# A graph-attention kernel with the step orders and PSUM banks of all its engines laid out anew

## What was changed

All five lists get a new order, and the steps of TensorE other banks. Every engine's work stays what it was, but for a few steps that change between two engines that can both do them (W, A, LNXb). No function is touched. On TensorE the first five steps were B, T, B, T, B with the transposes of graph 1 behind them; now they are B, B, T, T, B, and the G steps of graph 0 stand ahead of and between the transposes of graph 1. In SYNC_ORDER the first weight parts are loaded ahead of graph 1's input.

```diff
 TENSOR_ORDER = (
-    (0, 0, "B", 0), (1, 0, "T", 0, 0), (2, 0, "B", 1), (3, 0, "T", 0, 1), (4, 0, "B", 2), (5, 1, "T", 0, 0),
-    (6, 1, "T", 0, 1), (7, 0, "G", 0, 0), (1, 0, "G", 0, 1), (3, 0, "G", 0, 2), (0, 0, "H", 0, 0), (2, 0, "H", 0, 1),
-    (4, 1, "G", 0, 0), (7, 0, "U", 0, 0), (1, 0, "U", 0, 1), (3, 1, "G", 0, 1), (5, 1, "G", 0, 2), (6, 0, "X", 0, 0),
-    (0, 0, "X", 0, 1), (2, 1, "H", 0, 0), (7, 1, "H", 0, 1), (1, 1, "U", 0, 0), (4, 0, "T", 1, 0), (3, 0, "T", 1, 1),
...
-    (6, 3, "S", 8), (0, 3, "S", 9), (3, 2, "P", 11), (7, 3, "O", 0), (4, 3, "S", 10), (1, 3, "P", 5), (6, 2, "O", 2),
-    (3, 3, "P", 6), (2, 3, "P", 7), (5, 3, "S", 11), (0, 2, "Y", 0), (6, 3, "P", 8), (1, 3, "O", 1), (3, 3, "P", 9),
-    (4, 2, "Y", 1), (2, 3, "P", 10), (5, 3, "O", 2, 0), (6, 3, "P", 11), (0, 3, "Y", 0, 0), (3, 3, "O", 2, 1),
-    (0, 3, "Y", 0, 1), (7, 3, "Y", 1, 0), (7, 3, "Y", 1, 1),
+    (0, 0, "B", 0), (1, 0, "B", 1), (2, 0, "T", 0, 0), (3, 0, "T", 0, 1), (4, 0, "B", 2), (5, 0, "G", 0, 0),
+    (6, 0, "G", 0, 1), (7, 1, "T", 0, 0), (0, 0, "G", 0, 2), (1, 0, "H", 0, 0), (2, 0, "H", 0, 1), (3, 0, "U", 0, 0),
+    (5, 1, "T", 0, 1), (6, 0, "U", 0, 1), (7, 1, "G", 0, 0), (4, 1, "G", 0, 1), (0, 1, "G", 0, 2), (1, 0, "X", 0, 0),
+    (2, 0, "X", 0, 1), (5, 1, "H", 0, 0), (3, 1, "H", 0, 1), (6, 0, "T", 1, 0), (7, 1, "U", 0, 0), (4, 0, "T", 1, 1),
+    (0, 1, "U", 0, 1), (1, 0, "G", 1, 0), (2, 0, "G", 1, 1), (5, 0, "G", 1, 2), (6, 0, "H", 1, 0), (3, 0, "H", 1, 1),
+    (4, 0, "U", 1, 0), (7, 0, "U", 1, 1), (0, 2, "T", 0, 0), (1, 2, "T", 0, 1), (2, 1, "X", 0, 0), (5, 1, "X", 0, 1),
...
+    (1, 3, "S", 4), (2, 2, "P", 5), (6, 2, "S", 9), (3, 3, "P", 1), (4, 3, "P", 2), (1, 2, "S", 10), (6, 3, "S", 5),
+    (7, 2, "P", 6), (3, 1, "Y", 0), (2, 3, "S", 6), (0, 2, "P", 7), (4, 1, "Y", 1), (6, 3, "P", 3), (1, 3, "S", 7),
+    (7, 2, "S", 11), (5, 2, "P", 8), (2, 2, "O", 0), (6, 3, "P", 4), (7, 3, "P", 5), (0, 3, "S", 8), (1, 2, "O", 1),
+    (5, 2, "P", 9), (6, 3, "O", 0), (0, 2, "P", 10), (7, 3, "S", 9), (5, 2, "P", 11), (3, 3, "P", 6), (4, 3, "S", 10),
+    (0, 3, "P", 7), (5, 2, "O", 2), (7, 3, "S", 11), (3, 3, "O", 1), (0, 3, "P", 8), (4, 2, "Y", 0), (2, 3, "P", 9),
+    (1, 2, "Y", 1), (5, 3, "P", 10), (7, 3, "O", 2, 0), (6, 3, "P", 11), (0, 3, "Y", 0, 0), (2, 3, "O", 2, 1),
+    (0, 3, "Y", 0, 1), (3, 3, "Y", 1, 0), (3, 3, "Y", 1, 1),
 )
 SCALAR_ORDER = (
-    (0, "ROW"), (0, "T", 0, 0), (0, "W", 0), (0, "T", 0, 1), (0, "W", 1), (0, "W", 2), (0, "W", 3), (0, "B", 0),
-    (0, "W", 4), (0, "W", 5), (1, "T", 0, 0), (0, "G", 0, 0), (0, "W", 6), (0, "B", 1), (0, "B", 2), (0, "G", 0, 1),
-    (0, "G", 0, 2), (1, "T", 0, 1), (0, "HH", 0, 0), (0, "HH", 0, 1), (0, "W", 7), (0, "E", 0, 0), (1, "G", 0, 0),
-    (0, "EH", 0, 0), (0, "E", 0, 1), (1, "G", 0, 1), (0, "EH", 0, 1), (0, "W", 8), (0, "W", 9), (0, "W", 10),
...
+    (0, "ROW"), (0, "B", 0), (0, "B", 1), (0, "W", 0), (0, "T", 0, 0), (0, "T", 0, 1), (0, "W", 1), (0, "W", 2),
+    (0, "W", 3), (0, "W", 4), (0, "W", 5), (0, "G", 0, 0), (0, "W", 6), (1, "T", 0, 0), (0, "G", 0, 1), (0, "G", 0, 2),
+    (0, "B", 2), (0, "W", 7), (0, "HH", 0, 0), (1, "T", 0, 1), (0, "W", 8), (0, "HH", 0, 1), (0, "E", 0, 0),
+    (0, "EH", 0, 0), (1, "G", 0, 0), (0, "E", 0, 1), (0, "W", 9), (0, "W", 10), (0, "EH", 0, 1), (1, "G", 0, 1),
...
 )
 VECTOR_ORDER = (
-    (0, "LNXa", 0), (0, "LNXa", 1), (0, "LNXb", 0), (0, "LNXb", 1), (1, "LNXa"), (0, "T", 0, 0), (0, "W", 0),
-    (1, "LNXb"), (0, "T", 0, 1), (0, "W", 1), (0, "W", 4), (0, "W", 5), (0, "W", 6), (0, "G", 0, 0), (0, "G", 0, 1),
-    (0, "G", 0, 2), (1, "T", 0, 0), (1, "T", 0, 1), (0, "H", 0, 0), (0, "H", 0, 1), (0, "U", 0, 0), (0, "U", 0, 1),
-    (1, "G", 0, 0), (1, "G", 0, 1), (2, "LNXa"), (0, "X", 0, 0), (0, "X", 0, 1), (1, "G", 0, 2), (0, "N", 0, 0),
...
+    (0, "LNXa", 0), (0, "LNXa", 1), (0, "LNXb", 0), (0, "LNXb", 1), (0, "T", 0, 0), (0, "T", 0, 1), (0, "W", 1),
+    (1, "LNXa"), (0, "W", 3), (1, "LNXb"), (0, "W", 4), (0, "G", 0, 0), (0, "W", 5), (0, "W", 6), (0, "G", 0, 1),
+    (1, "T", 0, 0), (0, "G", 0, 2), (0, "H", 0, 0), (0, "H", 0, 1), (0, "W", 7), (1, "T", 0, 1), (0, "U", 0, 0),
+    (0, "U", 0, 1), (0, "W", 8), (2, "LNXa"), (1, "G", 0, 0), (1, "G", 0, 1), (1, "G", 0, 2), (0, "X", 0, 0),
...
 )
 GPSIMD_ORDER = (
-    (0, "LNXp", 0), (0, "LNXp", 1), (1, "LNXp"), (0, "W", 2), (0, "W", 3), (0, "MASK"), (0, "HL", 0, 0), (1, "MASK"),
-    (0, "W", 7), (0, "E", 0, 0), (0, "HL", 0, 1), (0, "E", 0, 1), (0, "EL", 0, 0), (0, "EL", 0, 1), (0, "W", 8),
...
+    (0, "LNXp", 0), (0, "LNXp", 1), (0, "W", 0), (0, "W", 2), (1, "LNXp"), (0, "MASK"), (0, "HL", 0, 0), (0, "E", 0, 0),
+    (0, "EL", 0, 0), (0, "E", 0, 1), (0, "HL", 0, 1), (0, "EL", 0, 1), (0, "X", 0, 0), (0, "X", 0, 1), (2, "LNXp"),
...
 )
 SYNC_ORDER = (
-    (0, "ldx", 0), (0, "ldx", 1), (1, "ldx"), (0, "W", 0), (0, "W", 3), (0, "W", 2), (0, "W", 1), (0, "W", 5),
-    (0, "W", 4), (0, "W", 6), (0, "W", 7), (1, "ldan"), (0, "ldan"), (0, "ldat"), (0, "W", 8), (0, "W", 10),
-    (1, "ldat"), (2, "ldx"), (0, "W", 9), (0, "VEC"), (0, "W", 11), (0, "W", 12), (3, "ldx"), (0, "W", 13), (2, "ldat"),
-    (2, "ldan"), (0, "ldac"), (0, "stack", 0), (0, "stack", 1), (3, "ldan"), (3, "ldat"), (0, "stack", 2),
...
+    (0, "ldx", 1), (0, "ldx", 0), (0, "W", 0), (0, "W", 1), (0, "W", 5), (0, "W", 3), (1, "ldat"), (0, "W", 2),
+    (0, "W", 4), (1, "ldx"), (0, "W", 6), (0, "W", 7), (0, "ldan"), (0, "ldat"), (0, "W", 10), (0, "W", 8), (2, "ldx"),
+    (0, "W", 9), (0, "W", 11), (0, "VEC"), (0, "W", 12), (0, "W", 13), (1, "ldan"), (3, "ldx"), (0, "ldac"),
+    (2, "ldan"), (2, "ldat"), (0, "stack", 0), (0, "stack", 1), (3, "ldan"), (3, "ldat"), (0, "stack", 2),
+    (2, "stack", 1), (3, "stack", 0), (3, "ldac"), (2, "stack", 2), (3, "stack", 1), (0, "store"), (3, "stack", 2),
...
 )
```

More of the change, by code:

```diff
@@ L90 @@
 TENSOR_ORDER = (
[38 rows of a table removed]
[38 rows of a table added]
 )
 SCALAR_ORDER = (
[34 rows of a table removed]
[34 rows of a table added]
 )
 VECTOR_ORDER = (
-    (0, "LNXa", 0), (0, "LNXa", 1), (0, "LNXb", 0), (0, "LNXb", 1), (1, "LNXa"), (0, "T", 0, 0), (0, "W", 0),
[47 rows of a table removed]
+    (0, "LNXa", 0), (0, "LNXa", 1), (0, "LNXb", 0), (0, "LNXb", 1), (0, "T", 0, 0), (0, "T", 0, 1), (0, "W", 1),
[46 rows of a table added]
 )
 GPSIMD_ORDER = (
-    (0, "LNXp", 0), (0, "LNXp", 1), (1, "LNXp"), (0, "W", 2), (0, "W", 3), (0, "MASK"), (0, "HL", 0, 0), (1, "MASK"),
[17 rows of a table removed]
[19 rows of a table added]
 )
 SYNC_ORDER = (
-    (0, "ldx", 0), (0, "ldx", 1), (1, "ldx"), (0, "W", 0), (0, "W", 3), (0, "W", 2), (0, "W", 1), (0, "W", 5),
-    (0, "W", 4), (0, "W", 6), (0, "W", 7), (1, "ldan"), (0, "ldan"), (0, "ldat"), (0, "W", 8), (0, "W", 10),
-    (1, "ldat"), (2, "ldx"), (0, "W", 9), (0, "VEC"), (0, "W", 11), (0, "W", 12), (3, "ldx"), (0, "W", 13), (2, "ldat"),
-    (2, "ldan"), (0, "ldac"), (0, "stack", 0), (0, "stack", 1), (3, "ldan"), (3, "ldat"), (0, "stack", 2),
[3 rows of a table added]
+    (2, "ldan"), (2, "ldat"), (0, "stack", 0), (0, "stack", 1), (3, "ldan"), (3, "ldat"), (0, "stack", 2),
     (1, "stack", 0), (1, "ldac"), (3, "ldres"), (1, "stack", 1), (1, "stack", 2), (2, "stack", 0), (2, "ldac"),
-    (2, "stack", 1), (3, "ldac"), (3, "stack", 0), (2, "stack", 2), (3, "stack", 1), (3, "stack", 2), (0, "store"),
+    (2, "stack", 1), (3, "stack", 0), (3, "ldac"), (2, "stack", 2), (3, "stack", 1), (0, "store"), (3, "stack", 2),
     (1, "store"), (2, "store"), (3, "store", 0), (3, "store", 1),
```

## The program it belongs to

```python
# x: (32, 256, 384), adj: (32, 256, 256) of 0 and 1
h = relu(layernorm(x))
x = x + L0(h, adj)
h = relu(layernorm(x))
x = x + L1(h, adj)

def L0(h, adj):                     # two layers l
    adj_tri = triu(adj, k=1); diag_mask = triu(adj, k=0) - adj_tri
    for l in range(2):
        m_left, m_right = h @ W_left[l].T, h @ W_right[l].T
        u_left = einsum('bih,bjh->bij', h, m_left) / sqrt(384)
        u_right = einsum('bih,bjh->bij', h, m_right) / sqrt(384)
        u = u_left * adj_tri + u_left * diag_mask + u_right * swapaxes(adj_tri, 1, 2)
        e = exp(u) * adj
        attention = e / (sum(e, axis=2, keepdims=True) + 1e-10)
        h = relu(layer_norm(attention @ (h @ W_lin[l].T + b_lin[l]), ln_a[l], ln_b[l]))
    return h

def L1(x, adj):                     # 12 heads of 32 features
    q, k, v = x @ Wq.T, x @ Wk.T, x @ Wv.T + bv
    scores = q @ k.T * 384 ** -0.5 + 2 * adj        # per head
    scores = where(any(scores != 0, axis=-1), scores, -inf)
    return nan_to_num(softmax(scores)) @ v @ Wo.T + bo
```

## The kernel as it stood

| what | value |
|---|---|
| time, median of 3 | 247.57 us |
| the profiled execution's own time | 249.21 us |
| span of its slowest core, 3 | 247.3 us |
| spans of all cores | 244.7 to 247.3 us |
| TensorE (PE) busy | 234.7 us, 95% |
| VectorE (DVE) busy | 201.7 us, 82% |
| ScalarE (ACT) busy | 154.8 us, 63% |
| GpSimd (POOL) busy | 128.4 us, 52% |
| the chain that ended last, by engine | PE 76%, DMA 8%, DVE 8%, issue 3%, DMA queue 3% |

### Its profile

How to read it: one execution, slowest core, us unless ns; L and a number is a source line. 1 busy time by engine, 2 the same in 40 slices (tenths; PEclk the granted TensorE clock), 3 DMA queues, 4 the chain that set the end, 5 groups by cost and what they waited for, 6 DMA issues and landing times.

```text
span 247.3 us, 5299 instructions; the slowest of 8 cores (244.7 to 247.3 us)
## 1 busy us (share of the span) xinstructions
PE 234.7 (95%) x1750; PEld 219.0 (89%) x1750; DVE 201.7 (82%) x647; ACT 154.8 (63%) x461; POOL 128.4 (52%) x172
## 2 busy tenths in 40 slices
PE   2899998999999999999999999999999999799995
PEld 0399997999999999999999989898898888796783
DVE  3557489988997696898988988997988889889972
ACT  2354480653222614118676599987987999989980
POOL 2231893385226639217348373358548364857650
PEclk9999999999999999999999999999999999999999
DMA  6999910003800000032800506800516756407102
GB/s 162 279 315 319 287 62 1 3 1 92 213 6 3 0 1 3 0 92 70 201 0 4 127 4 152 195 18 0 127 36 138 174 123 135 129 1 194 64 26 104
DMA packets 15676, 23.86 MB, mean 97 GB/s; under 512 B 1185, under 2 KB 12449, under 8 KB 15650
## 3 DMA queue, kind: packets, MB, share of 16 engines
q1 hardware_dynamic: 15648, 23.53, 36.0%
q10 hardware_dynamic: 2, 0.00, 0.0%
HBM read 12.52 MB, written 1.57 MB: 57 GB/s over the span
## 4 chain that ended last, share of the span: by engine, by line
PE 76%; DMA 8%; DVE 8%; issue 3%; SPq 3%; ACT 1%; POOL 1%; DVEq 0%; ACTq 0%
PE ps_bank L1069 51%; PE ps_bank L1213 7%; PE ps_bank L1165 5%; PE ps_bank L1202 4%; PE ps_bank L1234 4%; DMA heads_a_qk_stack<-heads_a_qk_parts 3%; DMA always_residual<-in_x 3%; SPq L562 2%; PE ps_bank L1121 2%; DMA heads_b_qk_stack<-heads_b_qk_parts 2%; PE ps_bank L1243 1%; PE ps_bank L1172 1%; DVE always_pre_stats L852 1%; DVE heads_b_neg_t L1015 1%; DVE layers_a_g_lo L933 1%
## 5 line engine op out<-in xcount | busy, mean ns | idle before, releaser
L702 POOL TENSOR_TENSOR heads_a_prob<-heads_a_prob,heads_a_row_sum 128x512 f32<-128x512 f32 x31 | 32.2, 1040 | 31.8 <-DVE heads_a_row_sum L1037 31.6
L796 ACT ACTIVATE heads_a_prob<-heads_a_neg_t,heads_a_neg_max 128x256 f32<-128x256 f32 x72 | 36.0, 506 | 4.2 <-PE ps_bank L1213 3.4
L1015 DVE CUSTOM_DVE_ANT_0 heads_a_neg_t<-ps_bank,heads_a_adj_c 128x256 f32<-128x256 f32 x72 | 27.5, 417 | 3.4 <-PE ps_bank L1202 2.6
L754 ACT ACTIVATE layers_a_g_hi<-ps_bank 128x512 fp32r<-128x512 f32 x18 | 10.7, 597 | 18.3 <-PE ps_bank L1069 18.3
L1213 PE MATMUL ps_bank<-always_ident,heads_a_prob 128*128 128x128 f32 x144 | 21.5, 273 | 0.8 <-POOL heads_a_prob L702 0.8
L828 ACT ACTIVATE heads_a_prob_t<-ps_bank 128x512 f32<-128x512 f32 x36 | 20.0, 586 | 0.4 <-PE ps_bank L1213 0.2
L1213 PEld LDWEIGHTS ps_bank<-always_ident,heads_a_prob 128*128 128x128 f32 x144 | 16.7, 140 | 2.5 <-issue 2.2
L687 POOL TENSOR_TENSOR layers_a_h_lin_lo<-layers_a_z,layers_a_h_lin_hi 128x384 fp32r<-128x384 f32 x12 | 11.4, 954 | 13.8 <-ACT layers_a_h_lin_hi L768 13.8
L702 POOL TENSOR_TENSOR heads_b_prob<-heads_b_prob,heads_b_row_sum 128x512 f32<-128x512 f32 x12 | 12.5, 1040 | 7.5 <-DVE heads_b_row_sum L1037 7.5
L1069 PE MATMUL ps_bank<-layers_a_hT_hi,layers_a_hi_left 128*128 128x256 f32 x54 | 16.1, 299 | 0.0
L1202 PE MATMUL ps_bank<-heads_a_qk_stack 96*128 96x256 f32 x72 | 14.9, 304 | 1.1 <-DMA heads_a_qk_stack<-heads_a_qk_parts 0.7
(11 more groups left out here) (267 smaller groups left out, 908.1 us busy)
## 6 DMA issues: line engine op xcount, KB each, us to landing
heads_a_qk_stack<-heads_a_qk_parts SPq DMA_DIRECT2D x27, 256.0 KB, 4.1
heads_b_qk_stack<-heads_b_qk_parts SPq DMA_DIRECT2D x9, 256.0 KB, 4.1
layers_a_raw_lin<-in_w SPq DMA_DIRECT2D x2, 576.0 KB, 12.5
layers_a_mask<-in_adj_b SPq DMA_DIRECT2D x3, 384.0 KB, 7.2
out<-always_residual SPq DMA_DIRECT2D x3, 384.0 KB, 2.5
always_vecs<-in_vec SPq DMA_DIRECT2D x1, 960.0 KB, 16.0
always_residual<-in_x SPq DMA_DIRECT2D x2, 384.0 KB, 11.5
layers_a_adj_tr<-in_adj_t SPq DMA_DIRECT2D x3, 256.0 KB, 6.7
```

Of the source, the lines that this page charges most:

```text
L702: pool.tensor_tensor(pair, pair, scale, ALU.mult).then_inc(prob_ready["pool"].sem(g), 1)
L754: act.activation(gnn[g].g_hi[:, c, :], banks[BANK[g, *step]][:, :], ACT.Copy).then_inc(gnn_hi[l].sem(g), 1)
L796: ins = act.activation(heads[g].prob[:, k % PROB_BUFS, i, :], heads[g].neg_t[:, k % 2, i, :], ACT.Exp, bias=heads[g].neg_max[:, col:col + ...
L1015: ins = dve.tensor_tensor_reduce(heads[g].neg_t[:, k % 2, i, :], banks[BANK[g, *step]][:, i * NODES:(i + 1) * NODES], heads[g].adj_c[:, qb ...
```

## Measured

Change in run time: +3.0%.

The changed kernel takes 254.73 us (254.51 to 255.73 us, four runs), against 247.60 us (247.25 to 247.69 us) for the kernel before on the same chip: 1.0297 times, 95% interval 1.0279 to 1.0315, or 7.1 us more. The profiled execution of after took 254.51 us, with spans of 251.2 to 252.4 us. All medians and ratios here are of runs in the faster of the two states that this program shows, and one run of one experiment (275.89 us) fell in the slower.

A forecast was written before the change was run, and what follows sets the result against it. The prediction took TensorE to bound the kernel and summed 247.6 - 3.2 (head) + 0.7 (G waits) + 0.4 (adjacency) + 0.6 (shuffled orders) = 246.1 us, range 243.6 to 248.5 us.

The forecast's parts named there:

- TensorE bounds the kernel: Whole kernel: TensorE is busy 234.7 of 247.3 us, so a new order can only change gaps of about 12.6 us.
- The head gains 3.2 us: Head: graph 0's G steps go ahead of graph 1's transposes, so the first G starts near 10.2 us, 3.2 us earlier.
- The second and third G wait for splits on VectorE: Head: VectorE's later weight splits stand behind graph 1's statistics, so these G may wait; 0.7 us lost.
- The adjacency of graph 1 comes late: Loaded behind all weights, it lands near 32 us, about when graph 1's U steps need it; 0.4 us lost.
- The shuffled orders behind the head lose 0.6 us net: Behind the head: the engines' orders are shuffled with no instruction removed and hardly a gap to close; about 0.6 us lost.
- The strongest way to the other side: 100 to 230 us: late exponentials and reductions triple TensorE's 2.1 us of gaps, giving 249.7 us; slower had 0.20.

## Afterwards

### Why the prediction was wrong

The change made the kernel 7.1 us slower, from 247.60 to 254.73 us (ratio 1.0297, interval 1.0279 to 1.0315). I had forecast 246.1 us in a range of 243.6 to 248.5 us, and given 0.70 to faster.

**The main cause** is the new order of the late part, the attention heads of graphs 2 and 3, on all engines. With the changed kernel's orders replaced by the old ones from 173 us on (and the split of the k weights moved, see below) the kernel took 248.38 us; with the split moved alone it took 252.95 us. So the late orders, with the banks that go with them, cost 4.6 us, the split 1.8 us, and all the rest, the faster head included, 0.8 us. The traces agree: from the 175th of TensorE's 238 steps to the last the kernel before takes 43.6 us and the changed one 47.2 us (medians of the cores). Two kernels with the old orders at the end, joined at 177 and at 173 us, take 44.0 and 43.9 us, and the kernel before with the changed orders from 177 us on takes 47.4 us.

In the late part TensorE's first score step S of each chunk reads a stack that three transfers make from copies of the QK product. From 170 us on TensorE waited 4.0 us for these stacks in the changed kernel with the split moved, and 0.6 us with the old late orders put back (medians): 3.4 of the 4.6 us. Another 0.5 us are a longer wait of S for a bank that ScalarE reads, while a wait for GpSimd shrank by as much; about 1 us is busy time of TensorE, which the profile shows longer for the same matmuls, for a reason that stays open. Orders and banks were not tested apart.

The lists show two ways to such a wait. Ahead of the first S of graph 2 and of graph 3 less work stands between QK and S than before (56 matmuls for 85, and 65 for 76). In three other places the work is much the same (52 or 53 matmuls before, 54 to 58 after), but the trip from the start of QK to S grew, from 9.7 to 10.3, from 9.9 to 11.1 and from 11.1 to 11.9 us. One of these three was moved by itself: with the last QK of graph 2 and its copies ahead of graph 3's first scores on three engines, the changed kernel took 253.62 us, 1.1 us less. Which placements make up the remaining 3.5 us was not isolated. What an uncovered trip can cost shows the kernel before with that QK placed later, so that 19 matmuls instead of 53 stood between it and its reader: it took 259.29 us, almost 12 us more.

Point by point:

- **TensorE bounds the kernel, so a new order can only fill or widen its gaps:** right in the main. The span of the slowest core grew by 5.1 us, of which 3.0 us are gaps; its busy time grew too, from 234.7 to 236.8 us, with the same 1750 matmuls.
- **The head gains 3.2 us, as the first G no longer waits behind graph 1's transposes:** right in kind, too large in size. I read the start from the slowest core (13.42 us); the median over the cores is 12.47 us before and 10.39 us after, 2.1 us earlier. At the 23rd step after is 1.5 us ahead. The matmuls of G, 256 columns each, start 0.21 us apart, at 1.2 GHz, for 4.0 us where it was 3.1 us before, so some of the earlier start is spent at the lower clock.
- **The second and third G wait for splits on VectorE, 0.7 us:** about right. The trace has a wait of 0.40 us for a split of the left weights and a gap of 0.3 us inside the second G.
- **The adjacency of graph 1 comes late and costs 0.4 us:** it did not stop TensorE; the one place where TensorE waited from 30 to 62 us is another.
- **The shuffled orders behind the head lose 0.6 us net:** this is the step that failed. They lost about 8.6 us (7.1 us and the 1.5 us that the head had gained): 4.6 us in the late part and 1.8 us by the split. The trace has another 0.9 us between the 91st and the 139th step, where TensorE waits 0.8 us for a stack of graph 0; the rest isn't located. I took the few gaps of the old trace as a sign that there was little to lose, when they showed only how well the old order fitted. I compared the distance from QK to S in none of the lists, and none of the pairs that VectorE and GpSimd would form. That the change had put the split of the k weights on GpSimd, from VectorE, had no term of its own.
- **The strongest way to the other side, gaps between 100 and 230 us that triple:** the place was right, as TensorE's idle time from the 139th step to the last grew from 1.9 to 5.2 us (medians). The reason was half right, late steps of ScalarE and VectorE, and I gave it 249.7 us, 5 us too little, as I had seen neither the stacks nor the clash on VectorE.

**The 1.8 us of the split.** GpSimd's split of the k weights (128x1152, 2.67 us) started at 54.51 us, together with a 128x128 addition on VectorE. The kernel before had this split on VectorE, at 84 us. The addition took 2.81 us, against 0.29 to 0.30 us in 12 of its 16 instances on that core. ScalarE stood behind it with the relu of graph 2's transposes, and TensorE waited 1.6 us for them. With this split on VectorE, a little later, the addition took 0.29 us and the kernel 1.8 us less. The Trainium skill, page "SBUF — State Buffer", section "Who interferes with whom", states that a VectorE instruction with two inputs in SBUF contends with a GpSimd instruction that reads SBUF, and that issue order decides who is blocked. This trace agrees on the contention: the addition ended 0.14 us after the split. It doesn't show the order of issue, as the two started within 0.002 us of each other on every core.

**Why moving TensorE's steps alone didn't help.** With five products put ahead of the waiting scores in TensorE's list alone the kernel took 257.05 us, 2.3 us more. The last QK of graph 2 began 1.4 us earlier, but its transfers were issued 1.3 us later. By the lists ScalarE and VectorE still copied it only after graph 3's first scores, which had become later. Another 1.3 us were lost ahead of that, behind the first of the moves, for a reason that stays open.

### What to carry to other kernels

A step that leaves an engine, travels by DMA and comes back has to be moved on every engine of its chain. Count for each such trip the work that stands between its product and its first reader on the engine that waits, and compare it with how long the trip takes in the trace. A trace with few gaps says little about how a reshuffle will do: it shows how much one order loses, not how much the orders beside it would. Before a long two-input pass goes to GpSimd, see which VectorE instruction it will run beside, and who waits for that one.

### What the runs showed of the hardware

- VectorE and GpSimd got in each other's way by whole instructions: a 0.29 us addition took 2.81 us beside a 2.67 us pass of GpSimd, which was not slowed (the like passes took 2.68 to 2.74 us). Two more of these additions took 0.67 and 0.83 us; each had started 0.2 us after a GpSimd instruction, of 0.74 and 0.87 us. All three ended 0.14 to 0.15 us after the GpSimd instruction. In the kernel before, a 128x1152 split on VectorE took 2.13 us once, 1.84 us once and about 1.35 us the other four times (core 0).
- A wait costs more than itself when it is long. With the last QK of graph 2 put late in the kernel before, TensorE stopped for 7.7 us; the stop was followed by matmuls 0.32 us apart instead of 0.17 us, at granted clocks of 0.73 and 0.75 over 10 us each, and by later transfers for the next graph; the time grew by almost 12 us. In another kernel two waits of 0.8 and 1.5 us, with 0.9 us of work between them, were followed by a granted clock of 0.83 over 10 us. The single waits of up to 1.6 us in the changed kernel left it at 1.00.
- Three transfers of one stack (256 KB each in the profile page's count) take 1.3 us between the first and the last issue and 3.2 to 5.1 us from issue to landing. From the start of QK to the first S that reads the stack the shortest trips took 9.6 us.
